# The token products move from between y and o to between the two o products of a turn's first half

**Trace summary.** The page is one execution under the profiler, slowest core; times in us unless marked ns, Lnnn a source line. Parts: engine busy times, 40 slices in busy tenths (PEclk is TensorE's granted clock), DMA queues, the critical chain, the costliest instruction groups (busy, mean ns, idle before and its releaser), DMA issues.

```text
span 193.4 us, 7261 instructions
## 1 busy us (share of the span) xinstructions
PE 178.6 (92%) x2304; PEld 141.8 (73%) x2304; DVE 96.3 (50%) x232; ACT 93.8 (49%) x183; POOL 71.3 (37%) x184
## 2 busy tenths in 40 slices
PE   6879989699679989999999999999999999999992
PEld 6658667377657878777787888787787878778781
DVE  1084956962874736375264607444661745245110
ACT  2063962224618546364655556364555546365521
POOL 2423597403164316513830752275056312203000
PEclk9999999999999999999999999999999999999998
DMA  3999703023246556573836456473737556342522
GB/s 77 333 361 293 246 3 129 8 58 95 72 151 204 170 183 204 157 250 108 275 121 231 161 191 203 151 271 101 258 118 243 173 180 205 129 156 85 178 87 79
DMA packets 19081, 32.39 MB, mean 167 GB/s; under 512 B 5878, under 2 KB 5878, under 8 KB 19062
## 3 DMA queue, kind: packets, MB, share of 16 engines
q1 hardware_dynamic: 17744, 31.11, 49.7%
q0 software_dynamic: 1024, 1.05, 1.9%
q10 hardware_dynamic: 294, 0.01, 0.1%
HBM read 22.98 MB, written 9.18 MB: 166 GB/s over the span
## 4 chain that ended last, share of the span: by engine, by line
PE 61%; issue 10%; DVE 10%; ACT 7%; DVEq 7%; DMA 3%; POOL 0%; SPq 0%; ACTq 0%
PE o_ps L733 36%; PE y_ps L733 8%; PE z_ps L733 5%; DVE y_all L619 4%; PE spare_ps L733 4%; PE p_ps L733 4%; DVEq L667 3%; DVEq L657 3%; DMA w_sb<-in_L_cond_W_dram 3%; ACT yy L444 3%; DVE w_sel L667 3%; ACT z L477 1%; PE y_ps L745 1%; DVE z_sum L633 1%; ACT z_half L472 1%
## 5 line engine op out<-in xcount | busy, mean ns | idle before, releaser
L733 PE MATMUL o_ps<-g,yy 128*128 128x512 f32 x384 | 95.2, 396 | 0.0
L733 PEld LDWEIGHTS o_ps<-g,yy 128*128 128x128 f32 x384 | 70.8, 188 | 16.1
L340 POOL COPY u_sel<-u_tab 128x64 f32 x128 | 28.1, 243 | 81.8 <-PE z_ps L733 63.0
L330 POOL DMA_INDIRECT w_all<-in_L_cond_weights_dram,w_rows x32 | 31.6, 986 | 13.2 <-issue 9.6
L465 ACT ACTIVATE o_sb<-o_ps 128x512 f32<-128x512 f32 x32 | 19.1, 598 | 32.2 <-PE o_ps L733 32.0
L444 ACT ACTIVATE yy<-y_all 128x512 fp32r<-128x512 f32 x32 | 19.5, 633 | 25.4 <-DVE y_all L619 25.4
L633 DVE TENSOR_TENSOR z_sum<-z_ps,z_half 64x128 f32<-64x128 f32 x16 | 4.5, 283 | 43.2 <-ACT z_half L472 43.2
L626 DVE TENSOR_TENSOR yy<-y_all,yy 128x512 fp32r<-128x512 f32 x32 | 20.8, 690 | 2.8 <-ACT yy L444 1.6
L619 DVE COPY y_all<-y_ps 128x512 f32<-128x512 f32 x32 | 20.6, 686 | 0.5
L733 PE MATMUL o_ps<-v_sel,z 128*128 128x512 f32 x64 | 20.1, 394 | 0.0
L667 DVE COPY w_sel<-w2T 64x64 f32 x64 | 14.4, 226 | 8.9 <-issue 4.1
(11 more groups left out here) (124 smaller groups left out, 140.5 us busy)
## 6 DMA issues: line engine op xcount, KB each, us to landing
x_raw<-in_x_dram SPq DMA_DIRECT2D x16, 512.0 KB, 4.6
v_sel<-v_table SPq DMA_DIRECT2D x128, 64.0 KB, 2.1
out_dram<-o_sb SPq DMA_DIRECT2D x14, 512.0 KB, 3.1
w_sb<-in_L_cond_W_dram SPq DMA_DIRECT2D x4, 256.0 KB, 5.5
wb_sb<-in_L_cond_W_base_dram SPq DMA_DIRECT2D x4, 256.0 KB, 6.9
wp_sb<-in_L_cond_Wp_dram SPq DMA_DIRECT2D x2, 512.0 KB, 7.7
wt_sb<-in_L_cond_Wt_dram SPq DMA_DIRECT2D x1, 1024.0 KB, 9.8
out_dram<-o_sb SPq DMA_DIRECT2D x4, 256.0 KB, 2.4
```

The costliest lines, as they stand in the source:

```text
L330: pool.indirect_dma_start(out=w3_all[:, j, :], out_offset=None, in_=w3_flat, in_offset=bass.IndirectOffsetOnAxis(ap=w3_rows[:, j:j + 1], a ...
L340: nc.gpsimd.tensor_copy(u_sel[u % 2][:, :, b, RANK * part:RANK * part + RANK], u_tab[:, :, bass.ds(e, 1), :].rearrange("p k a r -> p k (a r)")
L733: return nc.tensor.matmul(dst, lhsT, rhs, start=start, stop=stop)
```

**Timings so far.**

| | us |
|---|---|
| median of 3 runs | 195.69 (192.87 to 198.59) |
| the profiled execution's own time | 195.3 |
| its span in the profile | 193.4 |
| TensorE busy | 178.6 (92%) |
| VectorE busy | 96.3 (50%) |
| ScalarE busy | 93.8 (49%) |
| GpSimd busy | 71.3 (37%) |
| granted TensorE clock, mean | 0.997 |
| one o product (yy by g01), as recorded | 0.396 |
| share of o products in the chain that ended last | 36% |

**Reference program.**

```python
# L0: dense, plus a low-rank path (rank 16, 4 experts)
x = x + x @ W_base.T + (((x @ Wt.T) @ A0[e0].T) @ B0[e0].T) @ Wp.T * s0[e0]
# L1: dense, plus a low-rank path (rank 16, 8 experts)
x = x + x @ W1.T + ((x @ A1[e1].T) @ B1[e1].T) * s1[e1]
# L2 and L3: mix the 64 tokens of a sample (8 and 200 matrices)
x = x + einsum('bct,bcd->bdt', x, W2[e2])
x = x + einsum('bct,bcd->bdt', x, W3[e3])
```

**Change tried.** In the half h == 0 of every turn but the last, the 16 token products leave their place behind `mix` (y) and go behind the first `apply` (o of the first pair), ahead of the second. Their waits (`token_ready`) leave the place ahead of z and go between the two v products that end the first `apply`. In the first turn the products stood between the two `apply` before; there only the waits move ahead by one product.

```diff
--- before.py
+++ after.py
@@ -870,7 +870,7 @@
                                           True, True)
                     last.then_inc(y_done, 1)
 
-            def apply(i, u):
+            def apply(i, u, ready=None):
                 n = u % 2
                 wait(pe, o_set, QUAD * i + u - 1)
                 pe.wait_ge(yl_set, QUAD * i + u + 1)
@@ -883,6 +883,8 @@
                 pe.wait_ge(v_twice, QUAD * i + u + 1)
 
                 mm(o_ps[n][:, :], z[:, n, :], v_sel[u][:, 0, :], False, False)
+                if ready is not None:
+                    token_ready(ready)
                 mm(o_ps[n][:, :], z[:, n, :], v_sel[u][:, 1, :], False, True).then_inc(o_done, 1)
 
             def half(i, h, first=False, last=False):
@@ -892,8 +894,6 @@
                 pe.wait_ge(u_placed, 4 * (QUAD * i + 2 * h + 2))
                 if more:
                     mix_ready(to, part)
-                if h == 0 and not first and not last:
-                    token_ready(i + 1)
                 wait(pe, z_summed, 2 * i + h)
                 for n in range(2):
                     for k in range(KC // 2):
@@ -905,12 +905,10 @@
                 done.then_inc(z_done, 1)
                 if more:
                     mix(part)
-                if h == 0 and not first and not last:
+                tokens = h == 0 and not last
+                apply(i, 2 * h, i + 1 if tokens else None)
+                if tokens:
                     token_mix(i + 1)
-                apply(i, 2 * h)
-                if h == 0 and first:
-                    token_ready(1)
-                    token_mix(1)
                 apply(i, 2 * h + 1)
 
             free_bank("gu1")
```

**After the run.** The edit cost 0.86% of the run time.

The changed kernel takes 195.82 us (median of 42 runs, 193.70 to 199.07). Over as many runs beside it the kernel before takes 194.40 us (191.83 to 198.97); the 195.69 us that the prediction started from was the median of three. The ratio, taken over the executions in the fast state alone, is 1.0086, 95% interval [1.0058, 1.0113] (the two medians over all executions differ by 1.4 us). So the change costs about 1.7 us, and the interval, times 194.4 us, is 1.1 to 2.2 us. I had forecast 0.8 us of gain.

The account below looks back on a forecast made before the run. TensorE was taken to set the loop's end, busy 92% of the span, its chain of waits mostly o products. 195.69 - 2.1 (wait) + 1.2 (new place) = 194.8, stated as 194.9 us; range 192.6 to 197.4 us.

Parts of the forecast that it names:

- The price of the place: Token products between the two o products: 0.66 us there less 0.47 behind y, 0.2 more per turn, 1.2 us in six.
- The gain of the wait: TensorE's idle time ahead of the z products, waiting for VectorE's token weights, should be gone: 2.1 us over six turns.
- ScalarE copies the token sums out: Copy some 0.9 us later, and the turn's first o behind it; TensorE wants both 3 us on, so no path effect.
- The rival's full latency: Token products cannot overlap neighbouring o products: 0.40 us each side, 6 x 0.8 = 4.8 less 2.1, for 198.4 us.

**Why the prediction was wrong.**

**The main cause.** The changed kernel is slower (194.40 to 195.82 us; ratio 1.0086, so about 1.7 us) because the token products now break into the run of large o products. TensorE then goes from large to small products and back once more per turn, which costs 0.35 us (9.12 us from z to the next half's z instead of 8.77), 2.1 us in six turns. With the products moved alone, all waits where they were, the turns showed the same 9.10 to 9.13 us and the kernel took 196.04 us against 192.76 (ratio 1.0166, interval 1.0070 to 1.0262, so 1.3 to 5.1 us of loss, which holds the 2.1). With only 4 of the 16 moved it was 9.11 us, so this is a price of the interruption, not of the number of products.

**The price of the place was put at 0.2 us a turn, and it is 0.35.** This is the first step that failed. I had 0.66 us for the token products in the new place less the 0.47 they cost in the old one. The 0.47 was right. The new place costs 0.82: 0.10 us on the way in (0.56 from the first v product to the next group, against 0.46 where large follows large; I had 0.08), 0.61 us from the first token product to the next o product (I took the 0.58 of the old place), and 0.11 us that I had left out. For the twelve o products behind the token products last 3.02 us, where twelve that follow large products last 2.91. I took the 3.02 for the normal pace, but it holds the price of coming back: nearly all of it lies between the first large product and the second (0.335 us from start to start instead of 0.231).

Seen the other way, the token products themselves cost 0.029 us each in either place (4 of them take 0.26 us up to the next o product, 16 take 0.61). What is left of the 0.61, 0.14 us, is the way back. In the old place y and the token products shared one interruption, in the new place each has its own. So 0.10 + 0.14 + 0.11 makes the 0.35.

The Trainium skill says, in "TensorEngine Tiling (Array Packing)", section "Key Properties", that changing the tiling mode drains TensorE. By that rule, the traces agree: the o products are recorded as 128*128 and the token products as 64*64, and the price was the same for 4 products as for 16. No run here changed the mode alone (size and number format of the products change with it), so that the drain is what takes the time is not shown.

**The gain of the wait was put at 2.1 us, and it is mostly smaller.** This is the second step that failed. Its mechanism was right: without the wait ahead of z, no turn idles there. The size was read from one execution. Its six waits come to 2.19 us, but the same program profiled again had 0.93 us, and the kernel with only the products moved had 1.55. They vary because TensorE is back at z 8.31 us after the last one, and VectorE has the weights ready 8.1 to 8.75 us after it. What moves the weights is one register load on VectorE's sequencer, from which the addresses of their copies come: it took 0.30 to 0.96 us, and the first copy started 0.50 to 0.53 us after its end every time. In the execution with 2.19 us of waits it was 0.60 to 0.93 us in the six turns, in the one with 0.93 us it was 0.30 to 0.41 in four of them and 0.56 and 0.90 in the others. With the wait moved alone the kernel was 0.3 us faster by time (ratio 0.9983 [0.9942, 1.0024]), and 0.5 to 0.7 us faster at equal granted clock, so 2.1 us are excluded.

**The first turn wasn't priced.** There TensorE waits over 1 us for the same weights, and I wrote nothing about it. The change moved this wait ahead of the second v product, which had run during the wait for free. That costs 0.44 us (10.72 instead of 10.28 us); with the wait put back in the first turn alone it was 10.28 again.

**What was right, and what was luck.** ScalarE copies the token sums out about 1.0 us later (0.9 was forecast), and the first o behind them, and this delays nobody: all halves without token products take 8.31 us, as before without their waits. The range of 192.6 to 197.4 us held the time, but it was set by the spread of three runs and says nothing for the mechanism: it holds gains and losses alike. The rival's full latency of 0.40 us on each side of the token products did not come; in its direction it was right.

**The sum.** Costs of 2.1 and 0.44 us, less the waits. In the two profiled executions that is 2.54 - 2.19 = 0.35 us, and their stretches from the first z to the last v differ by 0.29 (138.34 and 138.63). With waits of 0.93 us it is 1.6 us, which is what the times show (1.7, between 1.1 and 2.2). What stays open is how large the waits are on average: three traces give 0.93, 1.55 and 2.19, while the comparisons by time (the change, and the wait moved alone) want 0.3 to 0.9, with intervals wider than this difference. Why the register load takes 0.3 us in one turn and 0.9 in another is open too.

**What to carry to other kernels.**

Small products belong beside other small products: an interruption of large ones cost the same here whether 4 or 16 small ones went in. Read the price of a new place from the starts on both sides and from the first large product behind it, and take the undisturbed pace from a group that follows its own kind. A wait can be moved later without the work behind it; here the wait alone, moved by 0.5 us, gave an execution without idle TensorE, and moving the products with it cost more than the wait. Before a wait of a few tenths of a microsecond is counted as a gain, see it in more than one execution and look for the instruction that varies. Where an engine really waits, keep ready work ahead of the wait.

**What the runs showed of the hardware.**

Going from 128*128 to 64*64 products and back costs 0.35 us of TensorE (granted clock 1.00 in this stretch): 0.10 on the way in, 0.14 on the way back, and 0.11 more, nearly all between the first large product behind the small ones and the second (0.335 us instead of 0.231; the first is recorded 0.50 us long instead of 0.39). With 4 or with 16 recorded products between, it was the same. The 64*64 products themselves cost 0.029 us each in either place. A register load on VectorE's sequencer took 0.30 us in some turns and over 0.90 in others, in one and the same program, and the first copy whose address comes from it started 0.50 to 0.53 us after its end.
